# Splitting a row recurrence into two nearly equal chains forty steps earlier

## The diff under test

Two chains start at step 104 instead of 144. Until step 176 the border between them is at row 60 (steps 104 to 127), 76 (128 to 159) or 92 (160 to 175); from 176 it is at 128, as before. In these 72 steps input sums are made for two steps at once: the first chain's in odd steps, ahead of its hidden product; the second chain's in even steps, one half of the gates ahead of the first chain's hidden product and the other behind it. A piece that crosses row 128 is cut there. In the single-chain stretch all batches are now of four steps. The order in which columns run within an input matmul is turned: steps innermost instead of rows. The filler has other sizes.

```diff
-EDGE = 120
-ALONE = 144
+ALONE = 104
+MOVING = 176
...
+        def border(t):
+            return PART // 2 * (t // PART) + 12 if t < MOVING else HALF
+
         def chains(t):
-            return [(0, 0, rows(t))] if t < ALONE else [(0, 0, HALF), (1, HALF, rows(t))]
+            return [(0, 0, rows(t))] if t < ALONE else [(0, 0, border(t)), (1, border(t), rows(t))]
...
+        def pair(c, t):
+            if t >= MOVING:
+                return t, 1, chains(t)[c][1], chains(t)[c][2]
+            first = t - t % 2 if c else max(t - 1 + t % 2, ALONE)
+            steps = 1 if c == 0 and first == ALONE else min(2, MOVING - first)
+            return first, steps, chains(first)[c][1], chains(first + steps - 1)[c][2]
+
+        def double(c, t):
+            first, _, low, high = pair(c, t)
+            _, r0, r1 = chains(t)[c]
+            at = (t - first) * (high - low)
+            return [sums[:, c, k, at:at + r1 - r0] for k in range(2)]
...
-                x = img[used, x0:x0 + (b - a) * (WX - 1)].rearrange("p (r w) -> p w r", w=WX - 1)[:, 0:steps]
-                nc.tensor.matmul(to[:, :, a - r0:b - r0], tile(wx[half], k)[used], x, start=a == r0, stop=True, skip_group_check=True)
+                x = img[used, x0:x0 + (b - a) * (WX - 1)].rearrange("p (r w) -> p r w", w=WX - 1)[:, :, 0:steps]
+                nc.tensor.matmul(to.rearrange("p s r -> p r s")[:, a - r0:b - r0], tile(wx[half], k)[used], x, start=a == r0, stop=True, skip_group_check=True)
...
+            def input_sums(c, t, k):
+                _, steps, r0, r1 = pair(c, t)
+                for u in range(t, t + steps):
+                    loads(u)
+                of = c if t > ALONE else 0
+                pe.wait_ge(gates_ready[k][of], done(of, t - 1))
+                to = sums[:, c, k, 0:steps * (r1 - r0)].rearrange("p (s r) -> p s r", s=steps)
+                for half in range(2):
+                    a, b = max(r0, HALF * half), min(r1, HALF * (half + 1))
+                    if a < b:
+                        input_piece(to, t, steps, k, r0, a, b)
...
                     pe.wait_ge(high_ready[0], t - ALONE)
-                    if c == 1:
+                    if c == 1 or border(t) > border(t - 1):
                         pe.wait_ge(high_ready[1], t - ALONE)
...
-                    if n <= 40:
-                        ahead(640 if busy else 768)
-                    elif n <= HALF // 2:
-                        ahead(512 if busy else 832)
-                    else:
-                        ahead(544 if n <= 96 else 480)
+                if n <= 40:
+                    ahead(640 if busy else 768)
+                elif n <= HALF // 2:
+                    ahead(544 if busy else 832)
+                else:
+                    ahead(576)
+            for t in range(ALONE, MOVING):
+                (_, a0, a1), (_, b0, b1) = chains(t)
+                if t == ALONE or t % 2:
+                    for k in range(2):
+                        input_sums(0, t, k)
+                    if t < PART * 4:
+                        ahead(128)
+                if t % 2 == 0:
+                    ahead(224 if t < PART * 4 else 192)
+                    input_sums(1, t, 0)
+                hidden_sums(double(0, t), 0, t, a0, a1)
+                if t % 2 == 0:
+                    input_sums(1, t, 1)
+                    ahead(224 if t < PART * 4 else 192)
+                else:
+                    ahead(352)
+                hidden_sums(double(1, t), 1, t, b0, b1)
+            for t in range(MOVING, STEPS):
                 for c, r0, r1 in chains(t):
-                    input_sums(c, t, r0, r1)
-                    hidden_sums([sums[:, c, k, 0:r1 - r0] for k in range(2)], c, t, r0, r1)
-                if t < ALONE + 32:
-                    ahead(192)
-                elif t < ALONE + 56:
+                    for k in range(2):
+                        input_sums(c, t, k)
+                    hidden_sums(double(c, t), c, t, r0, r1)
+                if t < ALONE + 96:
                     ahead(128)
...
-                nc.scalar.copy(h[HIGH, 1:HALF + 1], h[LOW, 0:HALF]).then_inc(high_ready[0], 1)
+                nc.scalar.copy(h[HIGH, 1:border(t) + 1], h[LOW, 0:border(t)]).then_inc(high_ready[0], 1)
```

More of the change, by code:

```diff
@@ L1091, in single @@
         def single(t):
-            j = t // BATCH if t < EDGE else EDGE // BATCH + (t - EDGE) // 2
-            tau, n = t % (BATCH if t < EDGE else 2), rows(t)
-            return [sums[:, j % 2, k, tau * n:(tau + 1) * n] for k in range(2)]
+            n, at = rows(t), t % BATCH
+            return [sums[:, t // BATCH % 2, k, at * n:(at + 1) * n] for k in range(2)]
+        def pair(c, t):
[9 more added lines that the diff above has]
+            return [sums[:, c, k, at:at + r1 - r0] for k in range(2)]
         both = (LOW, HIGH)
@@ L1175, in input_piece @@
                 x0 = (a - HALF * half) * (WX - 1) + PAD + t - HALF * half
-                x = img[used, x0:x0 + (b - a) * (WX - 1)].rearrange("p (r w) -> p w r", w=WX - 1)[:, 0:steps]
-                nc.tensor.matmul(to[:, :, a - r0:b - r0], tile(wx[half], k)[used], x, start=a == r0, stop=True, skip_group_check=True)
-            starts = [*range(0, EDGE, BATCH), *range(EDGE, ALONE, 2)]
+                x = img[used, x0:x0 + (b - a) * (WX - 1)].rearrange("p (r w) -> p r w", w=WX - 1)[:, :, 0:steps]
+                nc.tensor.matmul(to.rearrange("p s r -> p r s")[:, a - r0:b - r0], tile(wx[half], k)[used], x, start=a == r0, stop=True, skip_group_check=True)
             def pieces(j):
[L1183 to L1189, removed]
+                n = rows(BATCH * j)
+                if n <= HALF // 2:
+                    return [[(k, 0, n)] for k in range(2)]
+                return [[(k, a, b)] for k in range(2) for a, b in ((0, n // 2), (n // 2, n))]
             def issue(j, turn):
-                t, n, steps, each = pieces(j)
+                t = BATCH * j
+                n = rows(t)
                 if turn == 0:
@@ L1196, in issue @@
                         if j >= 2:
[L1197 to L1207, removed]
+                            pe.wait_ge(gates_ready[k][0], t - BATCH)
+                for k, a, b in pieces(j)[turn]:
+                    input_piece(sums[:, j % 2, k, 0:BATCH * n].rearrange("p (s r) -> p s r", s=BATCH), t, BATCH, k, 0, a, b)
+            def input_sums(c, t, k):
[9 more added lines that the diff above has]
+                        input_piece(to, t, steps, k, r0, a, b)
             def hidden_sums(to, c, t, r0, r1):
@@ L1221, in hidden_sums @@
                                      start=False, stop=True, skip_group_check=True).then_inc(sums_ready[k][c], 1)
-            for turn in range(len(pieces(0)[3])):
+            for turn in range(len(pieces(0))):
                 issue(0, turn)
[L1225 to L1234, removed]
-                    if n <= 40:
-                        ahead(640 if busy else 768)
-                    elif n <= HALF // 2:
-                        ahead(512 if busy else 832)
-                    else:
-                        ahead(544 if n <= 96 else 480)
@@ L1241, in _ @@
-            for t in range(ALONE, STEPS):
-                for c, r0, r1 in chains(t):
-                    input_sums(c, t, r0, r1)
-                    hidden_sums([sums[:, c, k, 0:r1 - r0] for k in range(2)], c, t, r0, r1)
-                if t < ALONE + 32:
-                    ahead(192)
-                elif t < ALONE + 56:
+            for t in range(ALONE):
+                n, j, at = rows(t), t // BATCH, t % BATCH
+                hidden_sums(single(t), 0, t, 0, n)
+                each = len(pieces(j + 1)) if BATCH * (j + 1) < ALONE else 0
+                busy = each and at % (BATCH // each) == 0
+                if busy:
+                    issue(j + 1, at * each // BATCH)
+                if n <= 40:
[4 more added lines that the diff above has]
+                    ahead(576)
@@ L1281, in _ @@
             for t in range(ALONE, STEPS):
-                n = rows(t) - HALF
                 if t > ALONE:
[L1284 to L1289, removed]
+                    tanh_of_cell(1, t - 1, border(t - 1), rows(t - 1))
+                first_gates(double(0, t)[0], 0, t, 0, border(t))
+                last_gates(double(0, t)[1], 0, t, 0, border(t))
+                first_gates(double(1, t)[0], 1, t, border(t), rows(t))
+                tanh_of_cell(0, t, 0, border(t))
+                last_gates(double(1, t)[1], 1, t, border(t), rows(t))
                 shifted(t)
-            tanh_of_cell(1, STEPS - 1, HALF, H)
+            tanh_of_cell(1, STEPS - 1, border(STEPS - 1), H)
             act.wait_ge(added, STEPS // BATCH)
@@ L1373, in second_hidden @@
                 dve.wait_ge(tanh_ready[1], done(1, t))
-                new_hidden(LOW, 0, 1, t, HALF, rows(t))
-                new_hidden(HIGH, 1, 1, t, HALF, rows(t)).then_inc(high_ready[1], 1)
+                new_hidden(LOW, 0, 1, t, border(t), rows(t))
```

(12 more changed lines are left out.)

## The program it belongs to

```python
xs = jnp.moveaxis(i2s[:, :, :, :w], 3, 0)      # skewed input: row h is shifted right by h
def step(carry, xt):
    pc, ph = carry
    ph_shift = jnp.pad(ph, ((0, 0), (0, 0), (1, 0)))[:, :, :-1]
    s2s = einsum('oc,bch->boh', W1_prev, ph_shift) + einsum('oc,bch->boh', W1_cur, ph) + b1
    g = xt + s2s
    o, f, i = sigmoid(g[:, :bo]), sigmoid(g[:, bo:2*bo]), sigmoid(g[:, 2*bo:3*bo])
    nc = f * pc + i * tanh(g[:, 3*bo:])
    nh = o * tanh(nc)
    return ((nc, nh), nh)
_, hs = jax.lax.scan(step, (c0, c0), xs)       # 256 steps
```

## The kernel as it stood

| | before |
|---|---|
| median of 3 | 1379.58 us (1375.53 to 1406.16) |
| the profiled execution | 1378.07 us, span 1376.2 us |
| spans of the 8 cores | 1364.4 to 1376.2 us |
| TensorE busy | 1153.2 us (84%) |
| VectorE busy | 701.3 us (51%) |
| ScalarE busy | 513.2 us (37%) |
| GpSimd busy | 442.2 us (32%) |
| hidden products (L1220), first to last start | 661.3 to 1350.2 us |

### One profiled run, no edit

The page is one execution under the profiler, slowest core; times in us unless marked ns, Lnnn a source line. Parts: engine busy times, 40 slices in busy tenths (PEclk is TensorE's granted clock), DMA queues, the critical chain, the costliest instruction groups (busy, mean ns, idle before and its releaser), DMA issues.

```text
span 1376.2 us, 17079 instructions; the slowest of 8 cores (1364.4 to 1376.2 us)
## 1 busy us (share of the span) xinstructions
PE 1153.2 (84%) x5794; PEld 680.4 (49%) x5794; DVE 701.3 (51%) x2394; ACT 513.2 (37%) x1512; POOL 442.2 (32%) x412
## 2 busy tenths in 40 slices
PE   0299999472679999997999989888989999999992
PEld 0133333141564444332665566444458888777771
DVE  4355322444572645222344444554556777777772
ACT  0022222321715241221333333333346666777661
POOL 0111210000451101120364855454444444444432
PEclk9999999665678999998899999999999999999996
DMA  9998799896964444783899240130400400403105
GB/s 192 215 287 235 181 328 279 185 259 103 201 135 125 116 114 119 183 201 92 126 197 192 37 57 5 15 47 0 62 1 2 62 1 9 55 1 42 21 1 62
DMA packets 267096, 156.38 MB, mean 114 GB/s; under 512 B 158752, under 2 KB 258656, under 8 KB 266976
## 3 DMA queue, kind: packets, MB, share of 16 engines
q1 hardware_dynamic: 210240, 86.05, 33.8%
q10 hardware_dynamic: 46400, 35.14, 10.2%
q0 software_dynamic: 10368, 34.09, 9.4%
HBM read 70.56 MB, written 50.59 MB: 88 GB/s over the span
## 4 chain that ended last, share of the span: by engine, by line
PE 21%; DVE 15%; ACT 12%; issue 3%; DMA 0%; POOL 0%; SPq 0%; DVEq 0%; POOLq 0%
PE sums_ls L1220 11%; DVE hid_ls L1350 6%; PE sums_ls L1177 5%; ACT vals_ls L1262 5%; PE vals_ls L1142 4%; DVE ig_ls L1335 3%; DVE cell_ls L1340 3%; ACT vals_ls L1270 3%; DVE vals_ls L1330 2%; ACT hid_ls L1275 2%; ACT gate_ls L1266 2%; DMA st_ls<-stats 0%; POOL chunk_ls L1409 0%; DVE hid_ls L1353 0%; DVE wx L1322 0%
## 5 line engine op out<-in xcount | busy, mean ns | idle before, releaser
L360 PE MATMUL cps_l<-xb_l,wf_l 128*64 128x512 f32 x744 | 336.6, 607 | 0.0
L1177 PE MATMUL sums_ls<-img_ls,wx 128*128 128x128 f32 (+25 forms) x1176 | 309.6, 390 | 0.0
L1220 PEld LDWEIGHTS sums_ls<-hid_ls,wh 128*128 128x128 f32 x1472 | 196.0, 191 | 184.6 <-DVE hid_ls L1350 98.8
L1220 PE MATMUL sums_ls<-hid_ls,wh 128*128 128x128 f32 (+18 forms) x1472 | 245.2, 289 | 43.3 <-DVE hid_ls L1350 22.4
L1409 POOL TENSOR_SCALAR chunk_ls<-hid_ls 64x512 f32<-64x512 f32 (+15 forms) x98 | 136.0, 1388 | 353.0 <-DVE hid_ls L1350 153.3
L1142 PE MATMUL vals_ls<-ones_ls,wh 128*128 128x272 f32 (+7 forms) x562 | 209.9, 479 | 5.1 <-POOL ones_ls L1393 5.1
L1177 PEld LDWEIGHTS sums_ls<-img_ls,wx 128*128 128x128 f32 (+1 forms) x1176 | 195.3, 198 | 17.7 <-issue 12.2
L508 ACT ACTIVATE oc_l<-cps_l,nb_l 128x512 f32<-128x512 f32 x128 | 87.5, 687 | 306.2 <-PE cps_l L360 243.5
L1350 DVE SCALAR_TENSOR_TENSOR hid_ls<-gate_ls,vals_ls 64x128 f32<-64x128 f32 (+18 forms) x624 | 147.7, 237 | 96.1 <-ACT vals_ls L1270 91.1
L1262 ACT ACTIVATE vals_ls<-sums_ls,bias 128x128 f32<-128x128 f32 (+18 forms) x368 | 114.9, 312 | 209.5 <-PE sums_ls L1220 202.1
L358 PE MATMUL cps_l<-xa,wf_l 128*64 128x512 f32 x384 | 181.0, 621 | 9.5 <-issue 9.1
(11 more groups left out here) (160 smaller groups left out, 899.2 us busy)
## 6 DMA issues: line engine op xcount, KB each, us to landing
x<-oc_l ACTq DMA_DIRECT2D x252, 128.0 KB, 2.8
xb_l<-xa POOLq DMA_DIRECT2D x64, 258.0 KB, 4.1
xb_l<-xa_l POOLq DMA_DIRECT2D x64, 258.0 KB, 4.0
out_dram<-chunk_ls SPq DMA_DIRECT2D x30, 512.0 KB, 9.9
img_ls<-x SPq DMA_DIRECT2D x16, 896.0 KB, 18.6
xa<-in_x_dram SPq DMA_DIRECT2D x32, 256.0 KB, 12.1
xa_l<-in_x_dram SPq DMA_DIRECT2D x32, 256.0 KB, 12.7
xa<-x SPq DMA_DIRECT2D x8, 1024.0 KB, 26.0
```

Source lines behind the costliest of these rows:

```text
L360: ins = nc.tensor.matmul(cps[2 * C:P, b], wf[u][:, dw], copy_b[:, :, dw:dw + W], **f)
L1177: nc.tensor.matmul(to[:, :, a - r0:b - r0], tile(wx[half], k)[used], x, start=a == r0, stop=True, skip_group_check=True)
L1220: nc.tensor.matmul(to[k], tile(wh, k), hid[:, (t - 1) % RING, r0:r1], start=False, stop=True, skip_group_check=True).then_inc(sums_ready[k ...
```

## Expected

Latency of the column-by-column recurrence bounds the kernel, with VectorE, shared by two chains, setting the step. The 72 changed steps fall from 208 to 187 us; less 3 us for TensorE, 18 us gained: 1361 us, range 1349 to 1373.

## Timing with the edit

The kernel now needs 0.8% less time.

| | before | after |
|---|---|---|
| median of 5, same chip | 1376.46 us | 1366.19 us |
| ratio | | 0.992, 95% interval 0.9895 to 0.9946 |
| the profiled execution | 1378.07 us, span 1376.2 | 1365.93 us, span 1364.0 |

In some executions of both kernels the cores of a die show a lower granted clock and take some per cent longer; the medians count them, the ratio and the profiled executions do not. The forecast took its 18 us off 1379.58 us, the median before two more executions were added: so 1361 us is 5 us from the measured time, and the gain is 8 us from the measured gain.

What follows compares the result with a forecast made beforehand.

Steps and rivals of the forecast that it cites:

- The main cause: Steps 104 to 175, latency-bound recurrence: shorter operations in each trip, 21 us less than 208; nothing outside moves.
- The step: Two-chain stretch: 2.48, 2.62 and 2.75 us a step with borders 60, 76 and 92.
- a limit that did not act: VectorE, shared by two chains: nine operations and both tanh waits hold a step of about 60 rows at 2.49 us.
- Taking 0.07 us off for each operation: First chain's seven stations, from 128 to about 60 rows: about 0.07 us less at each, 0.49 us a trip.
- the bound that was set aside: First chain's own round trip: 2.9 us with a border at 128 becomes 2.4 us with one near 60.
- TensorE's share: Inputs, hidden products and filler on TensorE take back 3 us of the gain, leaving 18 us.
- The remark that side-by-side columns would leave room: TensorE input matmuls: if columns adjacent in memory go faster than 1.8 ns each, there is room; no size given.
- TensorE's work at the old rate: Inputs, hidden products and filler at the unchanged column rate: about 2.4 us a step at the start, up to 2.8 at the end.
- the sum: 72 steps of the stretch: 24 x 2.48 + 32 x 2.62 + 16 x 2.75 = 187 us, against 208.
- The way to a slower kernel: TensorE queue: inputs and filler ahead of a ready hidden product, steps of 3.0 us, kernel 1388 us; no separate chance given.

## Looking back

### Why the prediction was right on the side and the range, and 8 us too hopeful

**The main cause holds.** The forecast was that nearly equal chains shorten each operation of the round trip, that nothing outside steps 104 to 175 moves, and that the kernel ends at 1361 us. The kernel ended at 1366.19 us (before: 1376.46, ratio 0.992), and the gain is the shorter trip of the longer chain. With the border held at row 100, so that one chain had 100 rows and the other 13 to 77, a step took 2.70 us where chains of about 60 rows took 2.48 to 2.50, with TensorE's new inputs and filler in both; steps 104 to 119 then came to 43.44 us, beside 40.42 with equal chains and 44.25 with one. That the chains be nearly equal matters most there. Over steps 104 to 175 the unequal ones took 199.3 us, for 207.9 before and 197.3 with the change: 8.6 of its 10.6 us there came with a longest chain of 100 rows instead of 113 to 145, partly since a border that stays at row 100 does not pay for two of the moves told of below. The time outside moved by 0.6 us ahead of the stretch, nothing from step 182 on, and 1.0 us right behind it, which belongs to a move of the border.

**The step was sized well, but by a limit that did not act.** 2.48 us was forecast for a border at 60 and 2.53 was the mean of steps 104 to 119. For borders at 76 and 92 it was 2.62 and 2.75, and 2.69 and 2.76 were measured in undisturbed steps. Taking 0.07 us off for each operation as it goes from 128 to about 60 rows was right: first gates went from 0.34 to 0.28 us, the cell from 0.28 to 0.21. The forecast then said that the first chain's trip would allow 2.4 us and that VectorE, with nine operations for both chains, would hold a step at 2.49. VectorE does not set it: with the border at row 100 odd steps stayed at 2.70 us while the second chain grew from 13 to 77 rows, which would have lengthened VectorE's work. In the round trip of step 105, 2.48 us, the one delay lies on ScalarE, where the first chain's tanh of the cell follows the second chain's first gates, about 0.1 us; without it the trip is the 2.4 us of the bound that was set aside. That the two numbers agree is luck.

**TensorE's share was about right.** 3 us were set aside for it. The cut at row 128 alone costs 2.9 us: without it, step 122 took 2.61 us for 2.83. With the even steps' filler gone it took 2.53 us, as long as an odd one, and such steps came to 3.6 us less where the clock stayed up; the two savings overlap. So TensorE's queue does set the even steps, by way of ScalarE: in step 124 the second chain's product came late, its gates with it, and the first chain's tanh waited behind them for 0.45 us instead of 0.11. The remark that side-by-side columns would leave room held: the old column order in the changed kernel made an input 0.89 us long instead of 0.59 and the kernel 1373.88 us, where the kernel before took 1373.88 on the same chip (ratio 0.9998), no gain clear of noise. TensorE's work at the old rate had been put at 2.4 us a step at the start; with the old order it was busy without a pause there, 2.62 us a step. In the kernel before, the new order alone changed nothing (1.0014).

**The step that failed is the sum: it had no term for moving the border.** It said 24 steps at 2.48, 32 at 2.62 and 16 at 2.75 us, with nothing between them. The diff shows the wait: where the border grows, the first chain's hidden product needs rows of the second chain and waits for its last hidden state too. The two chains run half a trip apart, so the first waits out the second's half. Measured: step 127 took 3.82 us where odd steps take 2.53, step 159 4.02 and step 175 4.05, 1.3 to 1.4 us each. TensorE is idle meanwhile, and on some cores the granted clock falls to 0.50 afterwards. With the border held at row 76 steps 127 to 129 took 7.85 us for 9.59, and steps 159 to 161 8.37 for 10.34. The kernel took 1361.92 us then, where the kernel before took 1373.88 on the same chip (ratio 0.9906). The three moves cost 1.7 + 2.0 us, 1.3 us in step 175 and 1.0 us of low clock behind it, 6 us in all. Undisturbed steps (16 at 2.53, 8 at 2.72, 32 at 2.69, 16 at 2.76) would have made about 192 us of the 208; 190 were forecast with TensorE's 3, and 197.3 came. So the moves are 6 of the 8 us by which the gain fell short; the rest is steps that took a little longer than was said.

**The way to a slower kernel** was that inputs and filler would make even steps overrun to 3.0 us. The mechanism exists, but with the new order of columns it is worth 0 to 0.3 us in each of 28 steps. With the old order it comes close to its price: step 122 took 3.04 us and steps 104 to 175 203.6, and the gain was gone.

### What to carry to other kernels

Of two chains that take turns the longer one sets the step, so what counts is how short the longer one gets; alike is best, but 100 rows beside 13 to 77 already had most of the gain. The order of operations on an engine ties the chains together all the same: when the second chain's product is late, the first chain's next operation on ScalarE is late behind it. A boundary between them that moves is a meeting point: here it cost half a trip and, where an engine goes idle for it, whatever the clock takes afterwards, so move it seldom and count each move. When a chain gets shorter, work that used to hide under it must get shorter too: here the gain hung on the order in which one matmul's columns were read.

### What the runs showed of the hardware

- An idle stretch of TensorE of 1.2 to 1.3 us amid dense work was followed, on some cores and not on others, by a granted clock of 0.50 (1.2 GHz): behind the first move of the border on two of eight cores. With that move taken away no core's clock fell there. On core 1 of the changed kernel an idle of 1.27 us ends at 961.62; from 963 to 969 us the clock is 0.50, and the same filler group that took 0.81 us takes 1.47. The kernel before has one too on its core 1, after 1.21 us of idle from 942.35 (0.67 on the mean from 946 to 950).
- The low clock lasted 3 to 7 us behind each move of the changed kernel. With the even steps' filler left out it came on all eight cores behind the first move and lasted 3 to 27 us; with the filler kept and a last move of 52 rows it lasted 3 to 17 us. What sets its length is not shown.
- The fp32 input matmuls of two steps and 60 rows took 0.59 us for both gate halves with the two steps of a row side by side in the image, and 0.89 us with every column 263 words from the one before, even though the first order writes its neighbours apart into PSUM. With four steps side by side a piece of 224 columns took 0.43 us instead of 0.79.
- One more matmul of 2 columns delayed the next product by 0.2 us: 1.45 us between products for 1.24 in the first steps with the cut.
